# Layer 1 and the head inputs of the last graph, moved in among the head sums of the graph before it

**Trace summary.** How to read it: one execution, slowest core, us unless ns; L and a number is a source line. 1 busy time by engine, 2 the same in 40 slices (tenths; PEclk the granted TensorE clock), 3 DMA queues, 4 the chain that set the end, 5 groups by cost and what they waited for, 6 DMA issues and landing times.

```text
span 850.8 us, 25413 instructions
## 1 busy us (share of the span) xinstructions
PE 808.2 (95%) x10860; PEld 672.6 (79%) x10875; DVE 706.7 (83%) x1639; ACT 618.5 (73%) x736; POOL 295.2 (35%) x309
## 2 busy tenths in 40 slices
PE   6988999999999999999999999999999999996895
PEld 3765799867997689867998679976899679983794
DVE  5438887999879897989979898799879989796995
ACT  4755784987769785787768877597758977686862
POOL 0222541336223432326313362144423253225502
PEclk9999999999999999999999999999999999999898
DMA  7953127570469426491474704684154912660110
GB/s 277 180 121 68 55 76 103 100 150 17 117 95 143 107 73 110 68 178 50 125 104 86 164 1 127 102 139 111 50 126 58 193 52 76 96 108 26 51 29 25
DMA packets 167137, 83.70 MB, mean 98 GB/s; under 512 B 136656, under 2 KB 153808, under 8 KB 167024
## 3 DMA queue, kind: packets, MB, share of 16 engines
q1 hardware_dynamic: 159488, 66.87, 38.4%
q0 software_dynamic: 7392, 14.68, 10.0%
q10 hardware_dynamic: 144, 0.52, 0.2%
HBM read 58.85 MB, written 4.33 MB: 74 GB/s over the span
## 4 chain that ended last, share of the span: by engine, by line
PE 85%; DVE 9%; issue 3%; ACT 2%; DMA 0%; POOL 0%; POOLq 0%; DVEq 0%; ACTq 0%
PE ring L1331 22%; PE Z L1295 13%; PE ring L1261 13%; PE Z L1348 13%; PE ring L1308 11%; PE ring L1255 3%; PE ring L1364 3%; DVE ring L815 2%; PE ring L1196 2%; PE ring L1182 2%; ACT qT L655 1%; DVE x L993 1%; DVE cmat L868 1%; PE ring L1220 1%; PE Z L1331 1%
## 5 line engine op out<-in xcount | busy, mean ns | idle before, releaser
L682 ACT ACTIVATE steps<-sjrow,steepsi 128x1024 bf16<-128x1024 f32 x256 | 274.5, 1138 | 92.4 <-DVE cmat L868 70.2
L868 DVE TENSOR_TENSOR cmat<-steps,adj 128x1024 f16<-128x1024 bf16 x184 | 155.9, 892 | 35.8 <-PE ring L1331 21.4
L1295 PEld LDWEIGHTS Z<-vv,probs 128*128 128x128 f32 x1024 | 123.2, 192 | 21.4 <-issue 17.2
L1331 PE MATMUL ring<-vparts,cmat 128*128 128x66 bf16 x4224 | 134.8, 193 | 0.1
L1331 PEld LDWEIGHTS ring<-vparts,cmat 128*128 128x128 f16 x4224 | 133.3, 97 | 0.4 <-issue 0.2
L1261 PE MATMUL ring<-qT,xT 128*128 128x512 f32 x256 | 124.3, 608 | 0.6 <-DVE smax L815 0.6
L1295 PE MATMUL Z<-vv,probs 128*128 128x129 f32 x1024 | 123.4, 275 | 0.0
L504 POOL TENSOR_SCALAR vareps<-meanvar 128x4 f32<-128x4 f32 x64 | 14.7, 229 | 253.6 <-DVE meanvar L889 253.6
L698 ACT ACTIVATE probs<-ring 128x1024 f32<-128x1024 f32 x64 | 65.4, 1022 | 50.8 <-PE ring L1261 43.9
L1308 PE MATMUL ring<-vparts,adj 128*128 128x132 bf16 x1536 | 94.0, 222 | 0.0
L1308 PEld LDWEIGHTS ring<-vparts,adj 128*128 128x128 f16 x1536 | 93.3, 96 | 0.1
(11 more groups left out here) (133 smaller groups left out, 1305.0 us busy)
## 6 DMA issues: line engine op xcount, KB each, us to landing
sjrow<-sj_rows SPq DMA_DIRECT2D x31, 512.0 KB, 4.1
adj<-in_adj_dram POOLq DMA_DIRECT2D x14, 1024.0 KB, 11.1
cmat<-in_adj_dram SPq DMA_DIRECT2D x8, 512.0 KB, 7.7
x<-in_x_dram SPq DMA_DIRECT2D x8, 512.0 KB, 4.2
out_dram<-x SPq DMA_DIRECT2D x16, 256.0 KB, 2.4
xT<-in_xT_dram SPq DMA_DIRECT2D x7, 512.0 KB, 4.8
adjT<-adj SPq DMA_TRANSPOSE x64, 3.5
cmat<-adj SPq DMA_TRANSPOSE x56, 4.3
```

The lines of the kernel that those rows point to most:

```text
L682: act.activation(steps[:, n % STEPS, :], sjrow[:, h % 2, :], ACT.Relu, bias=steepsi[:, t, h:h + 1], scale=STEEP).then_inc(step_made, 1)
L868: dve.tensor_tensor(c_of[:, t, :], steps[:, n % STEPS, :], adjs[o.parity][:, t, :], ALU.min)\
L1295: last = pe.matmul(zq[:, q, 0:D + 1], probs[:, n % 2, j, q * P:(q + 1) * P], vv[:, kt, :], start=kt == 0 and q % 2 == 0, stop=kt == T - 1, ...
L1331: last = pe.matmul(s[:, jt, 0:VW], c_of[:, t, jt * P:(jt + 1) * P], vparts[:, t, h, part, :], start=t == 0 and part == 0, stop=t == T - 1 ...
```

**Timings so far.**

- time, median of 3: 854.04 us (854.03 to 854.42)
- the profiled execution's own time: 852.56 us
- its span: 850.8 us
- TensorE matmul busy: 808.2 us (95%)
- VectorE busy: 706.7 us (83%)
- ScalarE busy: 618.5 us (73%)
- GpSimd busy: 295.2 us (35%)
- chain that ended last: TensorE 85%, VectorE 9%, issue 3%, ScalarE 2%
- mean granted clock of TensorE: 0.989

**Task.**

```python
x = _layernorm(x + attention(x, q = x Wq' + bq, k = x Wk', v = x Wv' + bv, no mask))   # layer 0
x = _layernorm(x + leaky((adj / rowsum(adj)) @ x @ W1' + b1, 0.01))     # layer 1
x = _layernorm(x + gat(x, adj, W2, a2))      # layer 2, four heads of 32
x = _layernorm(x + norm(adj + I) @ x @ B3)   # layer 3

# gat: Wh = x @ W2; s_i, s_j = Wh . a_src, Wh . a_dst  (per head)
e = s_i[:, :, None, :] + s_j[:, None, :, :]
e = jnp.where(e >= 0, e, 0.2 * e)
e = jnp.where(adj[..., None] > 1e-8, e, -1e9)
alpha = jax.nn.softmax(e, axis=-3)
out = jnp.einsum('bijh,bihd->bjhd', alpha, Wh)
```

**Change tried.** A step kind "joined" takes the place of "full" for graph 7, the last. In it layer 1 of graph 7 is issued between head 0 and head 1 of graph 6, the transpose of x2 and the projections of graph 7 go in around head 2 and head 3, and the second normalisation is applied by ScalarE in place of VectorE. Layer 3 of graph 6 comes after these, and ahead of head 0 of graph 7; ScalarE widens its tiles between the step tiles of graph 7. The normalisation of graph 6's x3 (layer 3) moves to the end of VectorE's program. The idle products ahead of the last graph's head 0 are gone. To make this possible c tiles, wide tiles, parts3, x2, x3, the s_j rows and the factors get other or second buffers, and three groups of the last graph are summed in Z.

```diff
         seq = []
+        if n == NB:
+            return of(n - 1, ("mask", 0), ("mask", 1), ("c", 1), ("c", 2), ("c", 3), ("out3", 0), ("out3", 1))
         if n == 0:
             seq += of(0, ("q", 0), ("v", 0)) + of(0, *[("s", t) for t in range(5)])
-        elif n < NB:
+        else:
             seq += of(n, ("s", 0), ("s", 1), ("s", 2)) + of(n, ("s", 3)) \
                 + of(n - 1, ("wh", 0), ("wh", 1)) + of(n, ("s", 4)) + of(n - 1, ("sj", 0))
-        else:
-            seq += of(n - 1, ("wh", 0), ("wh", 1), ("sjb", 0), ("sj", 0))
         for t in range(T):
             seq += of(n, ("st", t))
             if t < 3:
                 seq += of(n, ("s", 5 + t))
         masks, c = [("mask", 0), ("mask", 1)], [("c", h) for h in range(H)]
-        seq += of(n - 1, *(masks + (c if n < NB else c[1:])))
+        if n == NB - 1:
+            return seq + of(n - 1, *(masks + c[:1])) + of(n, ("out1", 0), ("out1", 1)) + of(n - 1, *c[1:]) \
+                + of(n, ("wh", 0), ("sjb", 0)) + of(n - 1, ("out3", 0), ("out3", 1))
+        seq += of(n - 1, *(masks + c))
         seq += of(n, ("out1", 0)) + of(n, ("out1", 1)) + of(n - 1, ("out3", 0)) \
             + of(n + 1, ("q", 0)) + of(n - 1, ("out3", 1)) + of(n + 1, ("v", 0))
         return seq
...
+    IN_Z = [("wh", NB - 1, 1), ("sj", NB - 1, 0), ("c", NB - 1, 0)]
...
+        wide_high_joined = sharing("wide_high_joined", [P, T // 2, N], F32R)
...
-        OLDER_T = {"full": cmat[:, 1, :, :], "last": adjs[NB % 2][:, :, :]}
-        C_OF = [cmat[:, 1, :, :], cmat[:, 0, :, :], maskb[:, :, :], cmat[:, 0, :, :]]
-
-        C_LAST = [cmat[:, 0, :, :], cmat[:, 1, :, :], adjT[:, :, :], maskb[:, :, :]]
+        OLDER_T = {"full": cmat[:, 1, :, :], "joined": adjT[:, :, :], "last": adjs[NB % 2][:, :, :]}
+        C_OF = {"full": [cmat[:, 1, :, :], cmat[:, 0, :, :], maskb[:, :, :], cmat[:, 0, :, :]],
+                "joined": [cmat[:, 1, :, :], cmat[:, 0, :, :], cmat[:, 1, :, :], cmat[:, 0, :, :]],
+                "last": [cmat[:, 1, :, :], cmat[:, 0, :, :], adjT[:, :, :], maskb[:, :, :]]}
...
+        parts3_joined = sharing("parts3_joined", [P, 2, T, D], F32R)
...
+        x2_of = [x2[:, :, :]] * (NB - 1) + [vv[:, :, 0:D]]
+        x3_of = [x3[:, :, :]] * (NB - 1) + [x0[:, :, :]]
...
+        sjT_of = [sjbuf[0:H, :]] * (NB - 1) + [qT[0:H, :]]
...
+        shift1_made = sem("shift1_made")
...
         def slot(name, g, k):
 
+            if (name, g.base, k) in IN_Z:
+                return Z
             return ring[PLACE[name, g.base, k] % SLOTS]
 
         def slot_of_head(kind, o, h):
 
-            return Z if kind == "last" and h == 0 else slot("c", o, h)
+            return slot("c", o, h)
...
+        def wide(kind, t):
+            high = wide_high_joined if kind == "joined" else wide_high
+            return wide_low[:, t, :] if t < T // 2 else high[:, t - T // 2, :]
...
+                    if kind != "last" and n == 1 and (o.base > 0):
                         rstd_of(3, o.before())
+                    if kind == "last" and n == 0:
+                        rstd_of(2, o.before())
                     if 1 + SPLIT_BY_DVE[kind] <= n < pieces + 1:
                         take_off(kind, o, n - 1, 0, None, high_made, rest_made)
                     if n >= 2 + SPLIT_BY_DVE[kind]:
...
                 if kind != "first":
                     split_values(kind, o)
-                    if kind == "last":
-                        rstd_of(3, o.before())
-                if kind != "last":
-                    rstd_of(0, g)
-                    degree_of(g)
+                if kind == "last":
+                    add_diagonal(kind, o)
+                    rstd_of(2, o)
+                    rstd_of(3, o.before())
+                    rstd_of(3, o)
+                    return
+                rstd_of(0, g)
+                degree_of(g)
+                if kind == "joined":
+                    rstd_of(1, g)
+                    add_diagonal(kind, o)
+                    return
                 if kind != "first":
                     if kind == "full":
                         add_diagonal(kind, o)
...
+            def normalise_x2(g, k):
+
+                act.wait_ge(shift1_made, k + 1)
+                x2 = x2_of[g.base]
+                for t in range(4 * k, 4 * k + 4):
+                    ins = act.activation(x2[:, t, :], x2[:, t, :], ACT.Identity, bias=shift[:, t:t + 1],
+                                         scale=rstd[:, 1, t:t + 1])
+                ins.then_inc(normed[1], 1)
+
+            def rest_of_joined(g):
+
+                o = g.before()
+                step_tile("joined", o, 14)
+                step_tile("joined", o, 15)
+                widen("joined", g, "agg1", range(0, 4))
+                step_tile("joined", o, 16)
+                step_tile("joined", o, 17)
+                widen("joined", g, "agg1", range(4, T))
+                for n in range(18, 22):
+                    step_tile("joined", o, n)
+                take_sums("agg1", g, agg1T, [0])
+                step_tile("joined", o, 22)
+                take_sums("agg1", g, agg1T, [1])
+                for n in range(23, 28):
+                    step_tile("joined", o, n)
+                normalise_x2(g, 0)
+                step_tile("joined", o, 28)
+                step_tile("joined", o, 29)
+                normalise_x2(g, 1)
+                step_tile("joined", o, 30)
+                take_group("last", g, "x2T", 0)
+                step_tile("joined", o, 31)
+
+            def last_graph(o):
+
+                older = o.before()
+                take_group("last", o, "wh", 0)
+                take_group("last", o, "wh", 1)
+                act.wait_ge(sjb_full, 1)
+                act.activation(sjrow[:, 0, :], whole(slot("sjb", o, 0)), ACT.Copy).then_inc(sjb_read, 1)
+                step_tile("last", o, 0)
+                factors(o)
+                take_group("last", o, "sj", 0)
+                for n in range(1, 4):
+                    step_tile("last", o, n)
+                widen("joined", older, "agg3", range(0, 3))
+                for n, tiles in ((4, [3]), (5, [4]), (6, [5]), (7, [6, 7])):
+                    step_tile("last", o, n)
+                    widen("joined", older, "agg3", tiles)
+                for n in range(8, 12):
+                    step_tile("last", o, n)
+                take_sums("agg3", older, agg3T, [0])
+                step_tile("last", o, 12)
+                take_sums("agg3", older, agg3T, [1])
+                step_tile("last", o, 13)
+                centre(older, 0)
+                step_tile("last", o, 14)
+                centre(older, 1)
+                for n in range(15, H * T):
+                    step_tile("last", o, n)
+                widen("last", o, "agg3", range(T))
+                for k in range(2):
+                    centre(o, k)
+                    take_sums("agg3", o, agg3T, [k])
...
+                c_of = C_OF[kind][h]
+                if kind == "joined":
                     if h == 1:
                         dve.wait_ge(low_made, o.count(NP, NP))
-                    elif h == 2 and (o.base < NB - 1):
+                    elif h >= 2:
+                        dve.wait_ge(full["c"], o.count(2 * H, 2 * (h - 1)))
+                elif kind == "last":
+                    if h == 2:
+                        dve.wait_ge(widened["agg3"], o.count(T))
+                    elif h == 3:
+                        dve.wait_ge(full["agg3"], o.count(2))
+                elif kind == "full":
+                    if h == 1:
+                        dve.wait_ge(low_made, o.count(NP, NP))
+                    elif h == 2:
...
+            def shift_x2(g, k):
+
+                ts = slice(4 * k, 4 * k + 4)
+                dve.wait_ge(rstd_made[1], g.count(2, k + 1))
+                dve.scalar_tensor_tensor(shift[:, ts], meanvar[:, 1, ts, 1], -1.0, rstd[:, 1, ts], ALU.mult, ALU.mult)\
+                    .then_inc(shift1_made, 1)
+
+            def rest_of_joined(g):
+
+                kind, o = "joined", g.before()
+                x2 = x2_of[g.base]
+                sums_of_masks(kind, o, 0)
+                norm_apply(0, g, x1, 1)
+                split_x1(g, 1)
+                sums_of_masks(kind, o, 1)
+                combine(kind, o, 0)
+                mins(kind, o, 2)
+                layer1_out(kind, g, 0)
+                norm_stats(1, g, x2, 0)
+                layer1_out(kind, g, 1)
+                norm_stats(1, g, x2, 1)
+                shift_x2(g, 0)
+                mins(kind, o, 3, range(0, 3))
+                shift_x2(g, 1)
+                mins(kind, o, 3, range(3, T))
+                combine(kind, o, 1)
+                largest_si(g)
+                combine(kind, o, 2)
+                top_si(kind, g)
+                guard_heads(kind, g)
+                for k in range(2):
+                    combine(kind, o, 3, slice(4 * k, 4 * k + 4))
+                    norm_stats(2, o, x3, k)
+
```

(133 more changed lines are left out.)

150 lines of the change are left out of this document (61 added, 89 removed).

**Forecast.** ScalarE was taken to set the pace from row sj (near 771): layer 3 to 789, 7.5 us to head 0, 6 us for it, ending near 802.5, 4 us later than before, with the rest unchanged: 858 us, range 849 to 864.

**Effect.** The edit cost 0.55% of the run time.

The changed kernel takes 858.82 us (median of 6 runs, 858.46 to 860.71) beside 854.23 us for the kernel before (median of 6 runs, 853.30 to 855.57). The ratio is 1.0055, 95% interval 1.0045 to 1.0066: slower by 4.6 us.

A forecast was written before the change was run, and what follows sets the result against it.

The forecast's parts named there:

- the path that was forecast: Last graph's head 0: ScalarE's pace in layer 3 delays its start to near 796.5, its end to near 802.5.
- a source of short waits: Layer 3 on ScalarE: waits for VectorE move its end from 786 at the earliest to near 789.
- The positions up to the factors: Up to the last graph's factors: head 3's minima near 757.5, head-zero row copy 767.5, factors 770, row sj 771.
- Fifteen microseconds of widening and steps: Layer 3 on ScalarE: eight widened tiles (0.97 us each), seven step tiles (1.05) between: 15 us, near 789 with waits.
- The term that was mis-sized: Last widened tile to head 0: 5 x 1.05 for steps, 2 x 0.58 for takings, 1 us of projections: 7.5 us.
- The hole is filled, but its length comes back.: TensorE's hole near the end: layer 3 fills it, but its length returns as TensorE waiting for ScalarE.
- The tail: After the last graph's head 0: mask sums, three heads, then 23 us after 827.9, all left alone by the change.

**Why the prediction was right, and where a step of it was off.**

- **Direction and time.** Forecast were 858 us, range 849 to 864, slower; measured are 858.82 us against 854.23, ratio 1.0055 (1.0045 to 1.0066). The direction came by the path that was forecast, ScalarE holding up layer 3 and so the last graph's head 0. That the time is within 1 us is in part luck, as the sizes below show.

- **The main cause: Z is held by a layer 3 whose sums ScalarE takes late, and VectorE has given back the head start that could have paid for it.** In the changed kernel graph 6's layer 3 stands in the accumulator Z ahead of the last graph's head 0, and ScalarE makes four step tiles between its last widening (789.39) and the first taking of the sums (793.45). With the first sums taken right after the last widening, two step tiles between the halves, and nothing else changed, the kernel took 856.61 us beside 855.11 for the kernel before, ratio 1.0011: 3.8 of the 4.6 us came back. In the trace the gain was 5.6 us, 2.6 of it TensorE's wait for the sums to be taken, and 2.9 the projections, last matmuls and head 0 going faster at a granted clock of 1.00 instead of 0.73. With two of VectorE's minima put ahead of its splits as well, the ratio was 0.9988, and with all the widenings ahead of step tiles 4 to 7 in place of that, 0.9988 too.

- **Why it did not gain.** The prediction followed ScalarE and named VectorE only as a source of short waits. The head-zero row is copied 7.1 us earlier than before (767.80 against 774.22, less the 0.7 us by which the changed trace runs late). But VectorE now has between it and the last minimum of head 0 the combine of graph 6's head 3 with its statistics (768.61 to 774.14) and both splits of graph 6's x3 (775.25 to 778.31 and 781.35 to 783.63), 10.9 us that stood elsewhere before. The last minimum ends 24.4 us after the copy instead of 17.3, and so at the same time as before: 792.16 less the 0.7 us, against 791.50. In the kernel before, TensorE took the rest of head 0 the moment this minimum was there (791.55). So there was hardly anything to win: the best order that was tried, with the full work, is 1 us faster than the kernel before (ratio 0.9988, 0.9978 to 0.9998). With seven eighths of VectorE's split of the head 0 values left out, which spared it 1.4 us, on top of the early sums and widenings, the mask sums began 1.4 us earlier and the time fell by about 1.1 us.

- **The positions up to the factors.** Forecast were the minima of head 3 waiting for head 1's buffer and the last of them near 757.5, the copy near 767.5, factors near 770, row sj near 771. The trace has 757.99 for the last minimum, the copy at 767.80, factors done at 770.26 and sj at 771.17. The positions fit, the reason for the first does not: head 1 was through near 746.3, as forecast (an estimate: 144 of the 336 matmuls that ran for 10.56 us from 741.76), and the first minimum of head 3 came at 748.54 without a wait, behind VectorE's own layer 1 work; the later ones waited 0.48 and 1.51 us for ScalarE's step tiles. So that the last came near 757.5 is luck.

- **Fifteen microseconds of widening and steps, 18 with waits.** The last widened tile was forecast near 789 and came at 789.39; step tile 6 waited 3.26 us for minimum 2, behind both splits of x3, as said. That wait is no cost by itself, though: with minima 2 and 3 made first it was gone, and the sums were taken only 0.3 us sooner, since the step tiles ahead of them waited for later minima instead (0.34, 2.01 and 0.36 us).

- **The term that was mis-sized.** From the last widened tile to head 0 the prediction counted 7.5 us, at the durations of an undisturbed stretch; it was 10.1 (789.39 to 799.45). TensorE's projections and last matmuls stood between the two takings and its granted clock was 0.73 from 790 to 800: they took 1.60 and 2.05 us, where the kernel with the early sums has 1.05 and 1.13. Head 0 took 6.96 instead of the 6.0 that was counted. So the mask sums came at 806.4, not 802.5: 7.4 us later than before, the 0.7 taken off, where 4 was forecast. The medians differ by 4.6 only: the profiled execution of the changed kernel was longer than its median (860.67 beside 858.82) and that of the kernel before shorter (852.56 beside 854.23), 3.5 us together. So the forecast time was nearer than its parts.

- **"The hole is filled, but its length comes back."** Half right. Its length came back, but layer 3 did not fill it: TensorE worked 1.51 of the 10 us from 770, waiting 8.91 us for VectorE's first split of x3 before layer 3 began, and only then for ScalarE's tiles. The prediction had all of that waiting on ScalarE.

- **The tail.** Left alone, as forecast: 52.5 us from the mask sums to the end in both traces.

- **The clock**, which the prediction left out of its sum, was low around TensorE's waits: granted were 0.54, 0.78 and 0.73 in the three stretches of 10 us from 770. Thirty idle products ahead of layer 3 made its first half 3.98 us instead of 6.67, but from 790 to 800 the granted clock was 0.50, the lower of its two levels, and the time was 1.0064 of the kernel before, no better. By the Trainium skill, TensorE: Matmul & The Clock Gate, section Part 1: The HAM clock gate, an array that has been idle runs at 1.2 in place of 2.4 GHz. The trace agrees: the first half of layer 3 took 6.67 us behind a wait of 8.91 us, and 3.98 behind the idle products.

- **Open:** why four executions of the changed kernel have spans of 856.7 to 857.0 us and two of 858.9. Slower projections and head 0 at the lower clock would fit the difference; only one of the executions, of 858.9, has a trace, so that isn't shown.

**What to carry to other kernels.**

Before work is moved into an idle stretch of one engine, ask which engine produces what ends that stretch: here VectorE had the last minimum ready at the same time in either order, so there was hardly anything to win. A shared accumulator that other work uses ahead of the critical group should be emptied by the first instruction that can do so; with four step tiles of 1.05 us ahead of the one that empties it, and the clock falling meanwhile, the kernel lost 3.8 of its 4.6 us. And a wait removed upstream pays only if nothing behind it on the same engine waits for the same producer: moving the two minima alone brought no gain (ratio 1.0071 beside 1.0055), and about 2 us once the sums were taken early (0.9988 beside 1.0011).

**What the runs showed of the hardware.**

- VectorE's two last minima of head 0, which take 0.7 us each elsewhere, took 3.2 us together in all eight traces (3.19 to 3.21). GpSimd's operations of the same moment in the changed kernel:

```profile
788.70 1.40 POOL L550 TENSOR_TENSOR vals_last<-vals_last,vparts 128x528 f32<-128x528 f32 x1
790.06 1.56 POOL L550 TENSOR_TENSOR vparts<-vals_last,vparts 128x528 bf16<-128x528 f32 x1
```

  The pair of minima runs from 788.95 to 792.16, beside these two. It takes 1.8 us more than twice 0.7. The Trainium skill, SBUF — State Buffer, section SBUF: two separate sides, has a VectorE operation with two SBUF inputs and a GpSimd operation that reads SBUF exclude one another on a shared pair of ports. The trace agrees as far as it goes, 3.2 us for two beside GpSimd operations of 1.40 and 1.56 us; no run here took GpSimd's work away.

- One run moved that overlap. In the changed kernel the first cast and subtraction of the head 0 values begin at 778.31 and 779.20, beside four GpSimd operations (776.45 to 779.66), and take 0.85 and 1.02 us. With minima 2 and 3 made first they begin at 779.78 and 780.25, after GpSimd's four have ended (778.60), and take 0.43 and 0.71 us. Beside GpSimd now stand the first four operations of x3's split (line 1017), and they take 2.48 us where they took 1.11 in the changed kernel. So VectorE gained next to nothing by it: its last minimum ends 24.2 us after the copy instead of 24.4.

- The four operations of that split, cut to an eighth of their columns, did not become an eighth as long: the last two, with no GpSimd operation beside them, went from 0.43 and 0.71 us to 0.20 and 0.23. The cast and the subtraction went from 0.86 to 0.62 us and from 1.02 to 0.58, both times beside GpSimd.
